# Attention scores from a stationary block that stacks two heads' high and low parts

### What does this kernel compute?

```python
q = proj(layernorm(x), w_q, b_q)      # (2, 16 heads, 2048, 32)
k = proj(ctx, w_k, b_k)               # (2, 16 heads, 128, 32)
scores = jnp.einsum('bhqd,bhkd->bhqk', q, k) / jnp.sqrt(jnp.float32(D_K))
attn = softmax(scores); out = einsum('bhqk,bhkd->bhqd', attn, v) @ w_o.T + b_o
x = x + jnp.tanh(g_xattn[0]) * out
x = x + jnp.tanh(g_ffn[0]) * moe(layernorm(x))
```

### Which lines change?

The two query tiles become one, `qT[:, chunk, half, token]`. Half 0 has the high parts of the chunk's heads 0 and 1 on partitions 0 to 63 and their low parts on 64 to 127; half 1 has the low parts of heads 2 and 3 on 0 to 63 and their high parts on 64 to 127. The high keys are written twice into `kbd_h`, the second time two heads further down, beside the low rows. Each half then takes two products of 256 columns, one with `kbd_h` and one with `kbd_l`. Both evictions of a query bank are written as two instructions of 64 partitions. The projected keys, before they are spread, move from the query tiles to `oT_h` and `oT_l`.

```diff
-            qT_h = sb("qT_h", [P, DC, GT], F32R)
-            qT_l = sb("qT_l", [P, DC, GT], F32R)
+            qT = sb("qT_high_over_low", [P, DC, 2, GT], F32R)
...
-        def kbd_blocks(kbd, n):
+        def kbd_blocks(kbd, n, at):
-            return kbd[n * DH:(n + 1) * DH, :].rearrange("p (b c h k) -> p b c h k", b=BATCH, c=DC, h=HQ)[:, :, :, n, :]
+            return kbd[at * DH:(at + 1) * DH, :].rearrange("p (b c h k) -> p b c h k", b=BATCH, c=DC, h=HQ)[:, :, :, n, :]
...
+        def halves(a):
+            return slice(a * (P // 2), (a + 1) * (P // 2))
...
             def query_hi(w, c):
                 await_filled(act, w, "q", c)
-                act.activation(qT_h[:, c, :], wbank(w.bank("q", c)), ACT.Identity,
-                               bias=bq_sb[:, c:c + 1]).then_inc(q_hi, 1)
+                for a in range(2):
+                    own = halves(a)
+                    ins = act.activation(qT[own, c, a, :], wbank(w.bank("q", c))[own, :], ACT.Identity,
+                                         bias=bq_sb[own, c:c + 1])
+                ins.then_inc(q_hi, 1)
...
             for n in range(HQ):
-                ins = act.activation(kbd_blocks(kbd_h, n), k_rows(qT_h, n), ACT.Copy)
-            ins.then_inc(kbd_h_ready, 1)
+                act.activation(kbd_blocks(kbd_h, n, n), k_rows(k_high, n), ACT.Copy)
             act.wait_ge(small_loaded, 16 * 8)
             act.activation(tgx[:], gates_in[:, 0:1], ACT.Tanh).then_inc(tanh_done, 1)
             act.activation(tgf[:], gates_in[:, 1:2], ACT.Tanh).then_inc(tanh_done, 1)
-            act.wait_ge(kbd_h_ready, 1)
-            for c in range(2):
-                query_hi(w, c)
+            query_hi(w, 0)
+            for n in range(HQ):
+                ins = act.activation(kbd_blocks(kbd_h, n, (n + 2) % HQ), k_rows(k_high, n), ACT.Copy)
+            ins.then_inc(kbd_h_ready, 1)
+            query_hi(w, 1)
...
                 for n in range(2):
                     c = 2 * (j // TPG) + n
-                    off = (g // GPB) * (DC * HQ * KEYS) + c * HQ * KEYS
-                    kh, kl = (k[:, bass.ds(off, HQ * KEYS)] for k in (kbd_h, kbd_l))
-                    ins = product(psum[:, 2 * (j % 2) + n, :], [(qT_h[:, c, ts], qT_l[:, c, ts], kh, kl)])
+                    for a in range(2):
+                        off = (g // GPB) * (DC * HQ * KEYS) + (c * HQ + 2 * a) * KEYS
+                        dst = psum[:, 2 * (j % 2) + n, 2 * a * KEYS:2 * (a + 1) * KEYS]
+                        pe.matmul(dst, qT[:, c, a, ts], kbd_h[:, bass.ds(off, 2 * KEYS)], start=True, stop=False)
+                        ins = pe.matmul(dst, qT[:, c, a, ts], kbd_l[:, bass.ds(off, 2 * KEYS)], start=False, stop=True)
...
             def query_lo(w, g, c):
                 dve.wait_ge(q_hi, DC * g + c + 1)
-                dve.scalar_tensor_tensor(out=qT_l[:, c, :], in0=wbank(w.bank("q", c)),
-                                         scalar=bq_sb[:, c:c + 1], in1=f32(qT_h[:, c, :]),
-                                         op0=ALU.add, op1=ALU.subtract).then_inc(work_drained[w.bank("q", c)], 1)
+                for a in range(2):
+                    own = halves(a)
+                    ins = dve.scalar_tensor_tensor(out=qT[halves(1 - a), c, a, :], in0=wbank(w.bank("q", c))[own, :],
+                                                   scalar=bq_sb[own, c:c + 1], in1=f32(qT[own, c, a, :]),
+                                                   op0=ALU.add, op1=ALU.subtract)
+                ins.then_inc(work_drained[w.bank("q", c)], 1)
```

More of the change, by code:

```diff
@@ L461, in tiles_of @@
                     for i in range(tiles)]
-        def kbd_blocks(kbd, n):
-            return kbd[n * DH:(n + 1) * DH, :].rearrange("p (b c h k) -> p b c h k", b=BATCH, c=DC, h=HQ)[:, :, :, n, :]
+        def kbd_blocks(kbd, n, at):
+            return kbd[at * DH:(at + 1) * DH, :].rearrange("p (b c h k) -> p b c h k", b=BATCH, c=DC, h=HQ)[:, :, :, n, :]
         def k_rows(src, n):
-            return src[n * DH:(n + 1) * DH, :, 0:BATCH * KEYS].bitcast(F32).rearrange("p c (b k) -> p b c k", b=BATCH)
+            return src[n * DH:(n + 1) * DH, :, :].bitcast(F32).rearrange("p c (b k) -> p b c k", b=BATCH)
+        k_high, k_low = oT_h[:, :, 0:BATCH * KEYS], oT_l[:, :, 0:BATCH * KEYS]
+        def halves(a):
+            return slice(a * (P // 2), (a + 1) * (P // 2))
         def rows_of(t, g):
@@ L697, in _ @@
                 act.wait_ge(work_filled[c % 2], c // 2 + 1)
-                act.activation(qT_h[:, c, 0:BATCH * KEYS], wbank(c % 2)[:, 0:BATCH * KEYS], ACT.Identity,
+                act.activation(k_high[:, c, :], wbank(c % 2)[:, 0:BATCH * KEYS], ACT.Identity,
                                bias=bk_sb[:, c:c + 1]).then_inc(w_hi, 1)
@@ L1329, in key_lo @@
                 dve.wait_ge(w_hi, c + 1)
-                dve.scalar_tensor_tensor(out=qT_l[:, c, 0:BATCH * KEYS], in0=wbank(c % 2)[:, 0:BATCH * KEYS],
-                                         scalar=bk_sb[:, c:c + 1], in1=f32(qT_h[:, c, 0:BATCH * KEYS]),
+                dve.scalar_tensor_tensor(out=k_low[:, c, :], in0=wbank(c % 2)[:, 0:BATCH * KEYS],
+                                         scalar=bk_sb[:, c:c + 1], in1=f32(k_high[:, c, :]),
                                          op0=ALU.add, op1=ALU.subtract).then_inc(work_drained[c % 2], 1)
@@ L1342, in spread_k @@
                 for n in range(HQ):
-                    ins = dve.tensor_copy(kbd_blocks(kbd_l, n), k_rows(qT_l, n))
+                    ins = dve.tensor_copy(kbd_blocks(kbd_l, n, n), k_rows(k_low, n))
                 ins.then_inc(kbd_l_ready, 1)
```

### Where does the old version spend its time?

The page is one execution under the profiler, slowest core; times in us unless marked ns, Lnnn a source line. Parts: engine busy times, 40 slices in busy tenths (PEclk is TensorE's granted clock), DMA queues, the critical chain, the costliest instruction groups (busy, mean ns, idle before and its releaser), DMA issues.

```text
span 1968.8 us, 31175 instructions
## 1 busy us (share of the span) xinstructions
PE 1843.2 (94%) x9682; PEld 1559.5 (79%) x9683; DVE 1226.2 (62%) x3243; ACT 1136.7 (58%) x2438; POOL 483.0 (25%) x350
## 2 busy tenths in 40 slices
PE   6899999997399999999999999999999999999996
PEld 4677777775297889889988988888888888998895
DVE  6578888866366554674476458665656556448643
ACT  3777777774166544674475457665655555448543
POOL 0333555554402020221032011311303031203301
PEclk8999999999599999999999999999999999999998
DMA  6022211212434351444255235544525252426512
GB/s 229 22 86 81 81 54 58 83 62 85 152 129 130 126 145 64 134 159 124 85 165 145 95 89 192 157 117 141 140 110 147 104 144 94 135 81 181 155 63 27
DMA packets 83990, 225.06 MB, mean 114 GB/s; under 512 B 12577, under 2 KB 13217, under 8 KB 83954
## 3 DMA queue, kind: packets, MB, share of 16 engines
q1 hardware_dynamic: 63042, 181.18, 26.2%
q0 software_dynamic: 20912, 43.42, 10.6%
HBM read 184.04 MB, written 40.52 MB: 114 GB/s over the span
## 4 chain that ended last, share of the span: by engine, by line
PE 81%; DVE 9%; issue 4%; ACT 3%; POOL 1%; DMA 1%; DVEq 0%; SPq 0%; POOLq 0%; ACTq 0%
PE banks L909 14%; PE banks L911 14%; PE banks L910 14%; PE banks L1211 10%; PE banks L1212 10%; PE banks L1213 10%; ACT prob L720 2%; PE banks L1165 2%; PE banks L971 1%; PE banks L1197 1%; PE banks L1196 1%; PE banks L983 1%; DVE stats L1347 1%; DVE nmax L1410 1%; POOL slot_table L615 1%
## 5 line engine op out<-in xcount | busy, mean ns | idle before, releaser
L1732 DVE TENSOR_TENSOR h_l<-h_f,h_h 128x768 fp32r<-128x768 f32 (+2 forms) x272 | 247.2, 911 | 548.8 <-ACT h_h L865 548.0
L864 ACT ACTIVATE h_f<-banks,b_cur 128x768 f32<-128x768 f32 (+2 forms) x272 | 235.5, 866 | 458.3 <-PE banks L911 458.0
L909 PE MATMUL banks<-xT_h,w_h 128*128 128x384 f32 (+4 forms) x1344 | 445.0, 331 | 7.7 <-issue 6.3
L911 PE MATMUL banks<-xT_h,w_l 128*128 128x384 f32 (+4 forms) x1344 | 443.5, 330 | 0.0
L910 PE MATMUL banks<-xT_l,w_h 128*128 128x384 f32 (+4 forms) x1344 | 443.0, 330 | 0.0
L684 POOL DMA_INDIRECT out_rows<-y_w,tab_cur x80 | 144.1, 1802 | 979.7 <-DVE y_w L1758 965.1
L1211 PE MATMUL banks<-w_h,h_h 128*128 128x512 f32 x896 | 355.0, 396 | 7.2 <-DVE h_l L1732 6.9
L1212 PE MATMUL banks<-w_l,h_h 128*128 128x512 f32 x896 | 351.3, 392 | 0.0
L1213 PE MATMUL banks<-w_h,h_l 128*128 128x512 f32 x896 | 350.0, 391 | 0.0
L909 PEld LDWEIGHTS banks<-xT_h,w_h 128*128 128x128 f32 x1344 | 254.4, 189 | 34.3 <-DVE xT_l L1723 8.0
L910 PEld LDWEIGHTS banks<-xT_l,w_h 128*128 128x128 f32 x1344 | 254.4, 189 | 16.9
(11 more groups left out here) (199 smaller groups left out, 2607.9 us busy)
## 6 DMA issues: line engine op xcount, KB each, us to landing
raw_w<-in_w SPq DMA_DIRECT2D x258, 512.0 KB, 4.1
out_rows<-x SPq DMA_DIRECT2D x33, 256.0 KB, 2.5
x_sb<-in_x SPq DMA_DIRECT2D x8, 1024.0 KB, 6.3
xr<-in_x SPq DMA_DIRECT2D x8, 1024.0 KB, 8.1
xn_rows<-xn SPq DMA_DIRECT2D x28, 256.0 KB, 2.1
b_sb<-in_b SPq DMA_DIRECT2D x16, 256.0 KB, 10.6
xg<-xn_rows,tab_next POOLq DMA_INDIRECT x85, 3.9
xn_rows<-x SPq DMA_DIRECT2D x5, 256.0 KB
```

What stands on the lines that cost most here:

```text
L864: act.activation(h_f[:, u % 2, cols], h_filling(u)[:, cols], ACT.Gelu, bias=bias)
L909: pe.matmul(dst, ah, bh, start=(i == 0), stop=False)
L911: ins = pe.matmul(dst, al, bh, start=False, stop=(i == n - 1))
L1732: return dve.tensor_tensor(h_l[:, u % 2, cols], h_f[:, u % 2, cols], f32(h_h[:, u % 2, cols]), ALU.subtract)
```

### What were the times without the change?

| what | before |
|---|---|
| median time of three runs | 1968.96 us |
| profiled execution: own time, span | 1970.61 us, 1968.8 us |
| mean granted TensorE clock | 0.975 |
| TensorE busy | 1843.2 us (94%) |
| VectorE busy | 1226.2 us (62%) |
| ScalarE busy | 1136.7 us (58%) |
| between 110 and 440 us, TensorE / VectorE / ScalarE / GpSimd busy | 315.7 / 263.2 / 246.3 / 157.7 us of 330 |
| granted clock in that stretch | 1.00 |
| between 450 and 500 us, TensorE / VectorE busy | 34.9 / 30.2 us of 50 |
| products of `kbd` and the query (three lines x 128) | 56.3 + 51.1 + 51.1 us |

### Did it help?

New time over old: 1.0213, so slower.

The changed kernel takes 2012.81 us, the median of five runs (2008.62 to 2014.22), beside 1968.96 us before. The ratio is 1.0213 with a 95% interval of 1.020 to 1.0225: slower by about 42 us (the two medians lie 43.9 us apart). The forecast was 1966 us, with 1951 to 1981 as its range. In the profiled executions the spans are 2007.7 and 1968.8 us.

What follows compares the result with a forecast made beforehand. The prediction took TensorE to set the pace of the attention stage. From 1969 us it took off 7 us gained over the groups and added 4 us at the start, giving 1966 us, range 1951 to 1981.

Steps and rivals of the forecast that it cites:

- The cost of the products: Score products on TensorE: 0.23 us for 512 columns, 0.12 for 256; a chunk falls from 0.69 to 0.48 us.
- The cost of a half eviction: Query evictions: time goes with columns, so each halved one adds 0.73 us on ScalarE and 0.75 us on VectorE.
- The start: Before the first step of attention: four more copies of K's high part cost about 4 us.
- TensorE sets the pace: Attention stage between 110 and 440 us: TensorE, busy 316 of 330 us, bounds it; score savings are 3.4 us per group.
- The drain of the work banks: Query bank's drain grows from 1.5 to 2.9 us; three of eight steps per group lose 0.42 us and wait 0.4 more.
- The way to the other side: Attention groups: VectorE, nearly full, delays maxima and context evictions; each group loses 1 us, 1981 us in all; slower: 0.30.
- 0.9 us per group forecast as gain: Attention groups: 3.4 us saved less 1.3 and 1.2 us leaves 0.9 us per group, 7 us in all.

### Why was the prediction wrong?

**The measured outcome and its cause.** The kernel got 42 us slower because each query eviction became two instructions of 64 partitions that take as long as one of 128 (0.68 us on ScalarE, 0.75 us on VectorE). That is more work for VectorE, which in the late groups of 512 tokens (the fifth to the seventh of eight) passes nearly all of it on to the group, and a later release of the bank that TensorE waits for. The kernel before with nothing but the halved evictions reached the experts 36.8 us later; the changed kernel loses 39.5 us there. With VectorE's eviction alone in halves it was 22.6 us, with ScalarE's alone 10.3 us.

**Where the forecast's sum went off.** The forecast had two parts: 27 us saved by the products less 4 us at the start, and 20 us paid for the halved evictions (2.5 us in each of eight groups), 3 us less in all. With the new products and whole evictions the attention stage became 1.9 us longer instead of 23 us shorter, and the halving cost 37.6 us instead of 20. Both misses count, the first for 25 us and the second for 18.

**The cost of the products: right.** A product of 512 columns was put at 0.23 us and one of 256 at 0.12 us. The scores run at 0.12 us, and TensorE's busy time in a group falls by 3.2 us.

**The cost of a half eviction: right.** It was taken to go with the columns and not the partitions. The medians are 684 and 745 ns for 64 partitions, 726 and 751 ns for 128 before. The Trainium skill has what this rests on for VectorE in "VectorE: DVE Perf Modes", section "Why `tensor_reduce` can't reduce along partition axis": it streams along the free dimension, and each of the 128 partitions is a lane of its own. The trace agrees, and shows it for ScalarE too.

**The start: the number right by luck.** Four more copies of the keys' high part were put at about 4 us, and the first score product does start 4.1 us later (46.31 instead of 42.18 us). The copies take 4.25 us of ScalarE, but they run beside TensorE's projections: with all of them and whole evictions the first score product came at 42.96 us, 0.8 us late. With the old products, no extra copies and halved evictions it came at 46.15 us, 4.0 us late. So it was the halved evictions, through a wait of 3.1 instead of 1.7 us for the first query bank and a stretch at the lower clock behind it, in which products of 512 columns start 0.43 us apart.

**"TensorE sets the pace": the step that failed.** The forecast took 316 busy microseconds out of 330 as proof that work taken off TensorE comes off the time. With the new products and whole evictions, so with the saving and almost without its price, the attention stage took 532.4 us instead of 530.5. Where the clock stayed at its upper level, 0.8 us of the 3.4 us saved in a late group arrived; where it fell for some microseconds, the group was 0.8 us longer than before. In three groups the waits of TensorE rose from 7.6 to 15.3 us. The order of the work ties three engines into one loop: TensorE fills a bank, ScalarE comes to it after the eight exponentials of a step, VectorE after the row maxima and the small operations, and the exponentials themselves wait for those maxima (13.3 us in three groups before). The forecast's own comparison was off as well. It had VectorE at 46 us per group after the change, level with TensorE's remaining 46 to 47 us, but 316 of 330 us is 51.7 us per group, and 3.4 us less is 48.3. Measured in the seventh group are 48.4 us for TensorE and 49.0 us for VectorE, whose 43 us were a mean over early and late groups (a late one had 45.2 of 54.2 us before). The Trainium skill warns of the reading in "Perfetto Trace Analysis", section "Identifying the Most-Contended Engine": the busy time of matmuls is a poor measure, since they are pipelined, and for TensorE it asks, beside the share of the peak rate, for the busy share of weight loads. By that, the late group before had TensorE at 39.0 of 54.2 us (72%) and VectorE at 83%. The trace and the experiments agree with the warning: of the two, it was VectorE's work that counted.

**The drain of the work banks: right in kind, far too small.** A bank's drain is the time from its filling to its release, ScalarE's eviction and then VectorE's. The forecast let the 0.42 us that a step's scores save turn into waiting at three steps of a group, and put 0.4 us more on each. The waits for the query's low part went from 0.3 to 5.5 us per group. The drain was counted as 1.4 + 1.5 us from the fill, but it starts when each engine gets to it: in the seventh group VectorE began 1.7 us after ScalarE's end, with ten small operations ahead, and the chunk before it had delayed those. Of the 37.6 us that the halved evictions cost with the new products, at most 23.0 us come from the work as such (the same work put behind the release of the bank), and some 15 us or more from the longer way to the release. That split isn't exact, since seven of VectorE's 32 added instructions took 0.8 us longer than a half did. The work counts most in the late groups (3.7 us of 4.5), the way to the release in the first three (11.1 us of 17.6). Signalling each half as it ends, with all the work kept, gave back 11.4 us of the attention stage, 9.8 us of it in the first three groups.

**The way to the other side: right in kind, about a quarter of the size.** "VectorE, in order and nearly full, delays maxima and context evictions" was named as the strongest way to a slower kernel, at a net loss of 1 us per group and 1981 us. In the late groups at the upper clock that mechanism was the main one, and the net loss was 3.7 us (57.87 instead of 54.18). VectorE's halved eviction alone measured 3.0 us per group there, the full length of its added work, while ScalarE's added 2.8 us cost 0.8 us. The busy shares before, 83% and 74%, pointed that way, but don't give these sizes. The 0.9 us per group forecast as gain needed VectorE to absorb nearly all of its 3 us.

**What stays open.** Why the clock falls in some groups and not in others wasn't found. Between 110 and 460 us it fell in all four kernels with products of 256 columns and in none of the four with products of 512. In the changed kernel this makes some 5 us (three stretches at 1.6 us each, an estimate). It isn't the main cause: with the old products and halved evictions the clock stayed at its upper level in the late groups, and they were still 58.5 us apart.

### What carries over to other kernels?

Where three engines take turns at each step, sum the work of each per period, before and after the change, from a late period and not from a mean over early ones; a 95% busy matmul row doesn't make TensorE the pace, and an engine that is 83% busy can pass on all that is added to it. A layout that lets TensorE stream fewer columns but splits an eviction by partitions pays the eviction's full time again on two engines; price it first, and on VectorE at nearly its full length. A bank's release is to be timed from when the engine reaches it in its order, not from when the bank is full, and where a tile is written in pieces, signal each piece. A start that is late by the forecast number may be late for another reason: ask what TensorE waited for.

### What did the runs show of the hardware?

A `scalar_tensor_tensor` on VectorE over 64 partitions and 512 columns, with both tensor inputs in SBUF (one tile of fp32r data, read as float32), took 746 ns (the median of 32), as long as one with an input in PSUM (745 ns). Seven of the 32 took 1.54 to 1.63 us. Each of the seven, and none of the others, started while a GpSimd `tensor_tensor` of 4.6 us on SBUF tiles was running, 1.0 to 1.1 us before its end.

Between 110 and 460 us the granted clock fell to 0.50 in all four kernels with products of 256 columns, for two to four microseconds and at most once in a group, and in none of the four with products of 512. The longest recorded wait of TensorE there was 2.1 us. Such a group was 1.6 us longer (55.01 and 53.40 us with whole evictions). A wait of 1.97 us at the same place of the changed kernel left the clock at 1.00:

```profile
406.00:408.00 2.00, 1.03 (x9) 0.82 (x7) 1.79 (x9) 2.00 (x10) 1.06 (x2) 1.00 0.02 1
408.00:410.00 2.00, 1.01 (x9) 0.17 (x9) 2.00 (x4) 0.58 (x1) 0.86 (x1) 1.00 0.01 0
410.00:412.00 2.00, 2.00 (x13) 1.66 (x10) 1.31 (x2) 1.87 (x10) 1.84 (x2) 1.00 0.00 0
```
